# Where VectorE rounds the FFN weight within a step of the graph loop

### What is the reference?

```python
def hypergraph_conv(x, adj, W, b):
    H = (adj != 0).astype(x.dtype)
    w = adj.reshape(N, -1)[:, :C]
    xw = einsum('ncd,hd->nch', x, W)
    Dn = 1 / einsum('nce,ne->nc', H, w)
    Be = 1 / H.sum(axis=1)
    m = Be[:, :, None] * einsum('nce,nch->neh', H, xw)
    return Dn[:, :, None] * einsum('nce,neh->nch', H, m) + b

# graph part: x = x + (conv2(layer_norm(relu(conv1(layernorm(x))))) + layernorm(x))
# FFN part, on v = layernorm(x):
x_scale = 448 / max(abs(v))                      # over all graphs
x_fp8 = clip(v * x_scale).astype(float8_e4m3fn)
w_scale = 448 / max(abs(weight))
w_fp8 = clip(weight.T * w_scale).astype(float8_e4m3fn)
out = x + matmul(x_fp8, w_fp8.T) / (x_scale * w_scale)
```

### What was edited?

`round_ffn_weight(n - 2)` is issued earlier in VectorE's list of steps 2 to 7: between `z_low(n, 1)` and `scale_xw(n, 0)`, and no longer between `x_aggregate(n + 2)` and `largest_v(n - 2)`. The instructions themselves are the same.

```diff
                     v_aggregate(n - 2)
                 if live(n):
                     z_low(n, 1)
+                if 2 <= n < 8:
+                    round_ffn_weight(n - 2)
                 if live(n - 1):
                     scale_xw(n, 0)
                 if n == G:
...
                     x_aggregate(n + 2)
                 if n == 0:
                     scale_w2()
-                if 2 <= n < 8:
-                    round_ffn_weight(n - 2)
                 if live(n - 2):
                     largest_v(n - 2)
                 if live(n - 1):
```

### Where does the old version spend its time?

How to read it: one execution, slowest core, us unless ns; L and a number is a source line. 1 busy time by engine, 2 the same in 40 slices (tenths; PEclk the granted TensorE clock), 3 DMA queues, 4 the chain that set the end, 5 groups by cost and what they waited for, 6 DMA issues and landing times.

```text
span 498.8 us, 9909 instructions
## 1 busy us (share of the span) xinstructions
PE 446.0 (89%) x3485; PEld 326.6 (65%) x3485; DVE 402.9 (81%) x1115; ACT 296.7 (59%) x643; POOL 370.6 (74%) x379
## 2 busy tenths in 40 slices
PE   2578999999999999999999999999999999947673
PEld 1325686767686857676777777777777776736551
DVE  4797778888888878888888888888888766688995
ACT  1269475757575758493949393939394958434340
POOL 3479687879686878788797979787878775119884
PEclk9888999999999999999999999999999999969997
DMA  8728464746362728191738292829262422102445
GB/s 286 233 43 211 101 153 112 143 99 147 73 181 54 192 45 200 33 212 43 200 55 202 54 202 54 204 51 210 47 169 45 84 43 55 32 1 102 193 168 210
DMA packets 111552, 61.62 MB, mean 124 GB/s; under 512 B 103808, under 2 KB 104704, under 8 KB 109456
## 3 DMA queue, kind: packets, MB, share of 16 engines
q1 hardware_dynamic: 110624, 59.79, 48.7%
q10 hardware_dynamic: 880, 1.21, 0.8%
HBM read 27.43 MB, written 8.39 MB: 72 GB/s over the span
## 4 chain that ended last, share of the span: by engine, by line
PE 64%; DVE 22%; ACT 6%; issue 4%; DMA 2%; ACTq 0%; DVEq 0%
PE banks L921 7%; PE banks L973 6%; PE banks L990 5%; PE banks L992 5%; PE banks L991 5%; PE banks L974 5%; PE banks L998 4%; PE banks L1000 4%; PE banks L999 4%; DVE x L902 4%; PE banks L1009 4%; PE banks L1008 3%; PE banks L1047 3%; PE banks L1046 3%; DVE r_parts L897 3%
## 5 line engine op out<-in xcount | busy, mean ns | idle before, releaser
L371 POOL TENSOR_TENSOR r_parts<-h,r_parts 128x512 f16<-128x512 f32 x64 | 75.7, 1185 | 23.3 <-ACT r_parts L461 21.5
L446 ACT ACTIVATE v<-x,rows 128x256 f32<-128x256 f32 x64 | 34.5, 589 | 64.4 <-POOL rows L363 64.4
L990 PE MATMUL banks<-w_hi,rT_hi 128*128 128x256 f16 x256 | 69.8, 273 | 1.2 <-DVE x L717 1.2
L991 PE MATMUL banks<-w_lo,rT_hi 128*128 128x256 f16 x256 | 69.8, 273 | 0.0
L992 PE MATMUL banks<-w_hi,rT_lo 128*128 128x256 f16 x256 | 69.8, 273 | 0.0
L921 PE MATMUL banks<-u_hi,H 128*128 128x257 f16 x256 | 57.9, 285 | 1.7 <-DVE H L620 1.7
L367 POOL TENSOR_TENSOR rT_lo<-rT_hi,rT_lo 128x512 f16<-128x512 f32 x30 | 35.0, 1167 | 31.6 <-ACT rT_lo L451 31.6
L433 ACT ACTIVATE m_hi<-banks,rows 128x256 f16<-128x256 f32 x64 | 28.9, 473 | 48.6 <-DVE rows L626 48.5
L973 PE MATMUL banks<-HT,m_hi 128*128 128x512 f16 x128 | 49.9, 390 | 7.9 <-DVE m_lo L630 7.5
L921 PE MATMUL banks<-u_lo,H 128*128 128x256 f16 x256 | 56.1, 275 | 0.0
L687 DVE SCALAR_TENSOR_TENSOR h<-banks,rows,b_all 128x512 f32<-128x512 f32 x64 | 45.3, 741 | 10.1 <-PE banks L1000 10.1
(11 more groups left out here) (175 smaller groups left out, 1211.1 us busy)
## 6 DMA issues: line engine op xcount, KB each, us to landing
v<-in_adj_dram SPq DMA_DIRECT2D x16, 1024.0 KB, 6.0
x<-in_x_dram SPq DMA_DIRECT2D x16, 512.0 KB, 6.5
out_dram<-x SPq DMA_DIRECT2D x16, 512.0 KB, 2.6
v<-in_L_gnn_W_dram SPq DMA_DIRECT2D x2, 512.0 KB, 11.5
rT_hi<-r_parts SPq DMA_TRANSPOSE x64, 3.2
rT_lo<-r_parts SPq DMA_TRANSPOSE x64, 2.4
b_all<-in_L_gnn_b_dram ACTq DMA_DIRECT2D x1, 256.0 KB, 6.8
v<-in_L_gnn_gamma_dram ACTq DMA_DIRECT2D x1, 256.0 KB, 7.7
```

The source lines that it names most:

```text
L371: nc.gpsimd.tensor_tensor(r_lo[:, t, :], h[:, t, :], r_hi[:, t, :], ALU.subtract).then_inc(r_lo_done, 1)
L990: nc.tensor.matmul(dst, rT_hi[:, t, k, :], w2_hi[:, k, :], start=(k == 0), stop=False)
L991: nc.tensor.matmul(dst, rT_hi[:, t, k, :], w2_lo[:, k, :], start=False, stop=False)
```

### What were the times without the change?

| | before |
|---|---|
| median of 3 runs | 503.09 us |
| profiled execution: its time, its span | 500.74 us, 498.8 us |
| TensorE busy | 446.0 us (89%) |
| VectorE busy | 402.9 us (81%) |
| GpSimd busy | 370.6 us (74%) |
| ScalarE busy | 296.7 us (59%) |
| granted TensorE clock, mean | 0.972 |
| duration of the parts 1 to 5 (us) | 1.34, 1.61, 1.34, 1.60, 1.61 |
| part 0, four small instructions | 92.36 to 93.06 us |
| first instruction of `make_u` (us), steps 2 to 9 | 83.41, 108.80, 134.83, 161.12, 187.14, 213.43, 239.71, 264.48 |
| the same, step 10 | 289.25 |

### Faster or slower?

The kernel now needs 1.1% less time.

The changed kernel took 498.39 us in the median of four runs (493.99 to 499.31), beside 502.71 us for the kernel before (four runs); the ratio is 0.9892 with a 95% interval of 0.9856 to 0.9927. The median is inside the range of 494.0 to 498.5 us, but by 0.1 us only. The profiled execution has a span of 496.3 us, only 2.5 us less than the 498.8 us of before. Where the rest went can be read from the traces.

What follows compares the result with a forecast made beforehand. TensorE sets the loop's pace unless VectorE brings m_lo late, as behind a part. Savings of 0.62 + 1.26 + 1.52 + 1.25 + 1.52 + 1.51 = 7.7 us give 495.4 us, range 494.0 to 498.5 us.

Steps and rivals of the forecast that it cites:

- The price of the old place: Behind a part at VectorE's step end, TensorE waits for m_lo; the six parts cost 7.7 us, all saved by the move.
- a part is as long at its new place as at the old one: Between z_low and scale_xw a part still takes 1.6 us, delaying scale_xw's first half and the mask by about 0.65 us.
- The new place was called free: VectorE idles 0.98 and 0.61 us before scale_xw's halves, so make_h and make_u start when they would have.
- its strongest counter-case: Part slows GpSimd's operations for h_rstd and v, or late mask delays transfers; ScalarE late, time stays 503 us; within 1%: 0.08.
- the argument that a late mask costs nothing: The mask, between scale_xw's halves, may come about 0.65 us late without delaying make_u, as it is for the next step.

### Why was the prediction right, and where it was off?

**The main cause.** The rounding of the FFN weight is cut into six parts, one in each of steps 2 to 7. In the kernel before, such a part stood on the chain that paces the loop: VectorE's add_o, inverted counts and m_lo came behind it, and TensorE's node sums waited for m_lo. Each step with a part of 1.6 us took 26.28 us, a step without one 24.77. At the new place, steps with a part take 24.77 to 24.95 us. Over steps 2 to 7 the loop is 7.17 us shorter (149.13 against 156.30 us), and a second trace of each kernel gives 149.12 and 156.32 us.

**The price of the old place** was forecast from the step lengths as 7.7 us, all of which was to be saved. The changed loop bears it out: its 149.13 us are six steps of 24.77 us (148.62 us) and 0.51 us more. So the old place's price is gone, and 0.51 of the 7.68 us are given back at the new one.

**The step that failed: a part is as long at its new place as at the old one.** The forecast took the 1.6 us along and let the first half of scale_xw be 0.65 us late. The part didn't make it late: it took 0.68 us, and VectorE still idled 0.48 us before the first half, for TensorE's product. The other 0.92 us had been a wait that the trace books as duration. GpSimd's r_low, a subtraction over 128x512, had started 0.10 us ahead of the part, and both read SBUF. With the parts left on the chain but one instruction later, where r_low is over, the longer ones took 0.68 us and their steps 25.34 us. So of the 1.51 us that a part cost, about 0.94 us came from this meeting with r_low and 0.57 us from the place on the chain; that run alone took 4.67 of the 7.17 us off the loop and had a ratio of 0.9905 (0.9873 to 0.9937). The Trainium skill, "SBUF — State Buffer", section "Who interferes with whom", states that VectorE's second pair of ports is shared with GpSimd as an exclusive lock, that a VectorE instruction with two SBUF inputs contends with a GpSimd instruction that reads SBUF, and that with one in a two-port mode whoever issues first has the pair while the other fully blocks. By that rule, the trace agrees for the parts with two SBUF inputs: 1.60 us behind r_low against 0.68 us. The parts with a single input waited too, 1.34 us against 0.42 and 0.48 us; that they ran in a two-port mode, as the rule would have it, no run here shows. One row of the trace differs from it: GpSimd's four-element operation for v started 0.82 us ahead of VectorE's mask and was still held up until the mask's end.

**The new place was called free; it costs 0.17 us for each part of 0.68 us,** three times in the loop, 0.51 us in all. The prediction had named the way as its strongest counter-case, that the part slows GpSimd's small operations for v, though with a far larger price. GpSimd's last one ends 0.32 us later against make_u, ScalarE starts normalising v 0.33 us later (2.22 us ahead of make_u instead of 2.55), GpSimd's xw_low, which follows ScalarE, moves deeper into make_u, and make_u takes 2.60 instead of 2.27 us. Of these 0.33 us, 0.17 us come through. A copy of such a part put into three further steps made each 24.94 us long again (24.77 without), and two copies 25.29 us, with ScalarE 0.66 us late. The parts of 0.42 and 0.48 us cost nothing: ScalarE was 0.07 us late behind them and their steps took 24.77 us. Part 0, four small instructions, cost nothing either. That the meeting of xw_low with make_u is the link from GpSimd's delay to the 0.17 us is read from the order in the timelines; no run took it apart from the rest.

That the error about the length did so little harm was luck in part. The two copies took 1.43 us together, nearest to the 1.6 us that the forecast reckoned with; they made the first half of scale_xw and the mask 0.40 us late, and the step lost 0.52 us. So the argument that a late mask costs nothing, since the mask is for the next step, doesn't hold: GpSimd's operation for v lasts until the mask's end, and ScalarE waits for it. The new place came out nearly free because the part was 0.68 us long.

**The median was 3.0 us above the forecast, and only 0.5 us of that is the loop.** The rest lies, as far as the traces show, in the start, ahead of all that the change touches. The first make_u of step 2 stood at 83.41 us in the profiled execution of before and at 88.37 us in that of after; when both kernels were run again, unedited, it stood at 88.21 and 84.50 us. In the four traces with a late start (88.04 to 88.37 us) TensorE's granted clock was 0.65 to 0.69 from 35 to 40 us, and a small instruction of VectorE meets a GpSimd addition of 2.35 us and takes 2.35 to 2.36 us; in the two with an early start (83.41 and 84.50 us) the clock was 1.00 there and the instruction took 0.23 us. The forecast subtracted from a median and had no term for this scatter of 4 to 5 us, and the first median stayed inside the range by 0.1 us only: that was luck. With six more runs of the changed kernel, 496.04 us in the median, beside seventeen of the one before, 503.68 us, the ratio was 0.9861 (0.9834 to 0.9888). The loop's 7.17 us in 503.7 would be a ratio of 0.986, inside that interval and near the lower edge of the first one (0.9856 to 0.9927). Why the clock falls at different times in different executions was not settled.

### What carries over to other kernels?

A duration in the trace can contain a wait for another engine. Before you move an instruction, look at what the other engines do at its old and new place, and compare with the same shape elsewhere: here 0.92 of 1.60 us were not the instruction's own, and shifting it by one neighbour on the same chain already gave two thirds of the gain in the loop. Filler work (work that nothing needs soon) belongs where its engine waits for the pacing engine. But an idle gap can have a second price, which is what the filler does to the engine that shares memory access with it; repeating the filler in steps that have none measures that price. And when the profiled spans differ by less than the step lengths say, compare the stretches ahead of the change first.

### What did the runs show of the hardware?

- VectorE's instruction over 128x512 float32 with two SBUF inputs took 0.68 us with GpSimd on four-element work only, and 1.60 us when a GpSimd tensor_tensor over 128x512 had started 0.10 us ahead. That one kept its usual 1.16 us.
- GpSimd instructions of four elements per partition wait as well: 2.08 instead of 1.01 us, lasting until VectorE's mask of 128x2048 was done, and 0.50 instead of 0.20 us, lasting until the part was done. VectorE's four-element instruction took 2.36 instead of 0.23 us when a GpSimd addition of 2.35 us had started 0.01 us ahead. Small doesn't mean immune.
- Starting first isn't always enough: the GpSimd instruction of 2.08 us had started 0.82 us ahead of the mask (183.00 against 183.82 us) and was held up all the same, while the mask kept its usual 1.22 us.
- The start of one and the same program scattered by 3.9 us (84.50 and 88.37 us to the same instruction) and by 4.8 us for the other kernel (83.41 and 88.21 us). The early starts had a granted TensorE clock of 1.00 from 35 to 40 us, the late ones 0.65 to 0.69.
